# Emptying the banks of the products with V at once, and quantising the feed forward without GpSimd

## The diff under test

In attention the reading of a V bank and its normalisation are taken apart. At step 3 ScalarE takes the logarithms of both banks ahead of the step's exponentials, and VectorE copies both banks into an SBUF tile (`avs`) ahead of its maximum; with these four done the banks may be written again, so the products with V run one in every step from step 3 on. The reciprocal is one exponential over 128 rows at step 4, and the multiplication one instruction over 128 rows at step 6. Both rows of the maxima are copied by ScalarE (before: one by VectorE, one by ScalarE). The fourth band product of a period moves from step 12 to 15, the exponential of the band values is cut in four pieces at steps 0, 2, 6 and 7 (before two, at 6 and 8), and the sums of the weights' absolute values come one step later.

In the feed forward VectorE scales all hidden values itself, straight from the PSUM bank that holds the scales, and the copy of that bank by ScalarE and GpSimd's part are gone. Quantisation of a block is done within the first four steps of the next, with two parts of f2 in each of those, and half of the second eight parts of f2 follow in steps 4 to 7. The last normalisation moves from VectorE to ScalarE (scale and bias of an activation), and the store of block 2 stands behind the last loads of w2.

```diff
 W_PB = 13
+F_STEPS = (9, 10, 12, 15)
+E_STEPS = (0, 2, 6, 7)
 NPT = 16
...
     def av_items(self, g):
         n, i = g // 16, g % 16
-        out = []
-        if i == 5 and n < NP:
-            out = [16 * n, 16 * n + 1]
-        elif i == 6 and n < NP:
-            out = [16 * n + 2, 16 * n + 3]
-        elif i >= 7 and n < NP:
-            out = [g - 3]
-        elif i <= 2 and n:
-            out = [g - 3]
-        return out
+        if i >= 3:
+            return [g - 3] if n < NP else []
+        return [g - 3] if n else []
     def av_parts(self, b, u):
     def p2_free(self, e, k):
         if k >= 2:
             e.wait_ge(self.sem["p2_act"], k - 1)
-        if k - 2 in self.m_slots:
-            e.wait_ge(self.sem["m_dve"], self.m_slots[k - 2] + 1)
     def pe_p1(self, e, g):
...
             if i == 0 and n:
-                e.wait_ge(s["nrm"], 2 * n - 1 + hp)
+                e.wait_ge(s["ln"], 2 * n - 1 + hp)
+                e.wait_ge(s["cx"], 2 * n - 1 + hp)
             e.wait_ge(s["p2_act"], self.k_s[a, hp] + 1)
...
         e.wait_ge(s["p2"], k + 1)
-        q = self.qmt(m, 1)
-        e.activation(self.qm[0:2, q:q + 512], self.p2(k)[0:2, :], AF.Copy).then_inc(s["p2_act"], 1)
+        q = self.qmt(m, 0)
+        e.activation(self.qm[64:66, q:q + 512], self.p2(k)[64:66, :], AF.Copy)
+        e.activation(self.qm[0:2, q + 512:q + 1024], self.p2(k)[0:2, :], AF.Copy).then_inc(s["p2_act"], 1)
     def act_exp(self, e, g, hp):
         s, k, x = self.sem, self.k_s[g, hp], 2 * g + hp
-    def act_e(self, e, n, hp):
-        s = self.sem
-        if hp == 0 and n >= 2:
+    def act_e(self, e, n, q):
+        s = self.sem
+        if q == 0 and n >= 2:
             e.wait_ge(s["u_out"], 32 * (n - 1))
-        e.wait_ge(s["eb"], 2 * n + hp + 1)
-        o = (n % 2 * 2 + hp) * 4 * WIN
-        e.activation(self.pw[:, o:o + 4 * WIN], self.sraw[:, o:o + 4 * WIN], AF.Exp).then_inc(s["pw"], 1)
-    def act_norm(self, e, n, hp):
+        e.wait_ge(s["eb"], 2 * n + q // 2 + 1)
+        o = (n % 2 * 8 + 2 * q) * WIN
+        e.activation(self.pw[:, o:o + 2 * WIN], self.sraw[:, o:o + 2 * WIN], AF.Exp).then_inc(s["pw"], 1)
+    def act_ln(self, e, n, hp):
         s = self.sem
         c, d = slice(64 - 64 * hp, 128 - 64 * hp), slice(64 * hp, 64 * hp + 64)
         e.wait_ge(s["ctx"], 2 * n + hp + 1)
         if n:
-            e.wait_ge(s["nrm"], 2 * n - 1 + hp)
-        e.activation(self.lnt[c, :], self.av(hp)[c, :], AF.Ln).then_inc(s["ln"], 1)
-        e.wait_ge(s["ln"], 2 * n + hp + 1)
-        e.activation(self.rc[d, :], self.lnt[c, :], AF.Exp, scale=-1.0).then_inc(s["rc"], 1)
+            e.wait_ge(s["rc"], n)
+        e.activation(self.lnt[d, :], self.av(hp)[c, :], AF.Ln).then_inc(s["ln"], 1)
+    def act_rc(self, e, n):
+        s = self.sem
+        if n:
+            e.wait_ge(s["nrm"], n)
+        e.wait_ge(s["ln"], 2 * n + 2)
+        e.activation(self.rc[:, :], self.lnt[:, :], AF.Exp, scale=-1.0).then_inc(s["rc"], 1)
     def act_abs(self, e, i):
         s = self.sem
         self.act_m(e, 0)
         for g in range(NG):
             n, i = g // 16, g % 16
+            if i == 3 and n:
+                self.act_ln(e, n - 1, 0)
+                self.act_ln(e, n - 1, 1)
             self.act_exp(e, g, 0)
-            if i == 3 and n:
-                self.act_norm(e, n - 1, 0)
             self.act_exp(e, g, 1)
-            w = self.abs_tile(g - 3)
+            if i == 4 and n:
+                self.act_rc(e, n - 1)
+            w = self.abs_tile(g - 4)
             if w is not None and w % 2 == 0:
                 self.act_abs(e, w)
-            if i == 3 and n:
-                self.act_norm(e, n - 1, 1)
             if self.f_at(g):
-                self.act_f(e, n + 3, i - 9)
-            if i in (6, 8):
-                self.act_e(e, n, i // 2 - 3)
+                self.act_f(e, n + 3, F_STEPS.index(i))
+            if i in E_STEPS:
+                self.act_e(e, n, E_STEPS.index(i))
             if self.m_at(g):
                 self.act_m(e, n + 1)
             if self.w_at(g):
...
-    def dve_mrow(self, e, m):
-        s, k = self.sem, self.k_m[m]
-        e.wait_ge(s["p2"], k + 1)
-        q = self.qmt(m, 0)
-        e.tensor_copy(self.qm[64:66, q:q + 512], self.p2(k)[64:66, :]).then_inc(s["m_dve"], 1)
-    def dve_normalise(self, e, n, hp):
+    def dve_ctx(self, e, n, hp):
         s = self.sem
         d = slice(64 * hp, 64 * hp + 64)
-        e.wait_ge(s["rc"], 2 * n + hp + 1)
+        if n and hp == 0:
+            e.wait_ge(s["nrm"], n)
+        e.wait_ge(s["ctx"], 2 * n + hp + 1)
+        e.tensor_copy(self.avs[d, :], self.av(hp)[d, :]).then_inc(s["cx"], 1)
+    def dve_normalise(self, e, n):
+        s = self.sem
+        e.wait_ge(s["rc"], n + 1)
+        e.wait_ge(s["cx"], 2 * n + 2)
         q0 = (n % 8) * S + (n // 8) * 512
-        e.tensor_mul(self.qt[d, q0:q0 + 512], self.av(hp)[d, :], self.rc[d, :]).then_inc(s["nrm"], 1)
+        e.tensor_mul(self.qt[:, q0:q0 + 512], self.avs[:, :], self.rc[:, :]).then_inc(s["nrm"], 1)
     def dve_abs(self, e, i):
         s = self.sem
...
             self.dve_v(e, 23 + 2 * (g - 16))
-            if g == 17:
-                self.dve_mrow(e, 0)
         self.dve_v(e, 30)
         self.dve_v(e, 31)
         for g in range(NG):
             n, i = g // 16, g % 16
-            if i == 14 and n + 1 < NP:
-                self.dve_mrow(e, n + 1)
+            if i == 3 and n:
+                self.dve_ctx(e, n - 1, 0)
+                self.dve_ctx(e, n - 1, 1)
             if g + LEAD in (24 * 16, 25 * 16):
                 self.dve_edge(e, (g + LEAD) // 16, 3, 160)
             if g + LEAD < NG:
                 self.dve_max(e, g + LEAD)
                 if (g + LEAD) % 16 == 15:
                     self.dve_m(e, (g + LEAD) // 16)
-            if i == 4 and n:
-                self.dve_normalise(e, n - 1, 0)
-                self.dve_normalise(e, n - 1, 1)
-            w = self.abs_tile(g - 3)
+            if i == 6 and n:
+                self.dve_normalise(e, n - 1)
+            w = self.abs_tile(g - 4)
             if w is not None and w % 2 == 1:
                 self.dve_abs(e, w)
             if g == 16 * W_PB + 6:
...
             e.dma_start(out=self.out_d[r:r + 128, :], in_=self.yt(b, tl)).then_inc(s["out%d" % tl], 16)
     def sp_ffn(self, e):
             if b == 4:
                 e.wait_ge(s["f1"], 4 * HC)
                 self.sp_y(e, 3)
-            for q in range(16 * (b - 1) + 6, 16 * (b - 1) + 11):
+            for q in range(16 * (b - 1) + 6, 16 * (b - 1) + 10):
                 self.sp_w2(e, q)
-            if b >= 2:
+            if b >= 2 and b < 4:
                 self.sp_out(e, b - 2)
-                if b < 4:
-                    self.sp_y(e, b - 1)
-            for q in range(16 * (b - 1) + 11, 16 * b + 6):
+                self.sp_y(e, b - 1)
+            for q in range(16 * (b - 1) + 10, 16 * b + 6):
                 if q < 64:
                     self.sp_w2(e, q)
+        self.sp_out(e, 2)
         self.sp_out(e, 3)
         for tl in range(4):
             e.wait_ge(s["out%d" % tl], 64)
         m.then_inc(s["hal_ps"], 1)
         for b in range(4):
             for j in range(8):
-                if b and j == 7:
-                    self.pe_f2(e, b - 1, 0, 7)
                 for c in range(4):
                     self.pe_f1(e, b * HC + 4 * j + c)
-                if b and j < 7:
-                    self.pe_f2(e, b - 1, 0, j)
-            for j in range(8):
+                if b and j < 4:
+                    self.pe_f2(e, b - 1, 0, 2 * j)
+                    self.pe_f2(e, b - 1, 0, 2 * j + 1)
+                elif b:
+                    self.pe_f2(e, b - 1, 1, j - 4)
+            for j in range(4, 8):
                 if b:
                     self.pe_f2(e, b - 1, 1, j)
-                if j == 4:
+                if j == 5:
                     self.pe_scale2a(e, b)
-                if j == 5:
+                if j == 6:
                     self.pe_scale2b(e, b)
         for hf in range(2):
             for j in range(8):
...
                     self.act_hab(e, b, j - 1)
-                if b >= 2 and j == 3:
+                if b >= 2 and j == 0:
                     self.act_sd2(e, b - 2)
+                if b >= 2 and j == 1:
+                    self.act_norm2(e, b - 2)
             self.act_silu(e, b, 7)
             self.act_hab(e, b, 7)
-            self.act_scb(e, b)
         for b in (2, 3):
...
-    def act_scb(self, e, b):
-        s = self.sem
-        e.wait_ge(s["s2_ps"], b + 1)
-        if b:
-            e.wait_ge(s["qp"], 28 * b)
-        e.activation(self.s2c[:, :], self.psm[:, :], AF.Copy).then_inc(s["scb"], 1)
-    def gp_ffn(self, e):
-        s = self.sem
-        for b in range(4):
-            e.wait_ge(s["scb"], b + 1)
-            for hc in range(4, HC, 2):
-                h = self.h2[:, hc * 512:(hc + 2) * 512].rearrange("p (c t) -> p c t", t=512)
```

(103 more changed lines are left out.)

## The computation

```python
# attention: 16 heads of 64, S = 2048, with relative positions clipped to +-32
scores = (einsum('bihd,bjhd->bhij', Q, K) + einsum('bihd,ijd->bhij', Q, rel_k)) / sqrt(64)
attn = softmax(scores)
ctx = einsum('bhij,bjhd->bihd', attn, V) + einsum('bhij,ijd->bihd', attn, rel_v)
x = layernorm(x + ctx @ Wo.T + b_o)
# feed forward: hidden size 4096
def act_quant(x):                        # one scale for a token
    scale = 127 / clip(max(abs(x), axis=-1), 1e-5)
    return clip(round(x * scale), -128, 127) / scale
def bit_linear(x, w): return act_quant(x) @ weight_quant(w).T     # weights -1, 0, 1 times a scale
h = silu(depthwise_conv1d(bit_linear(x, w1), conv_w, conv_b))     # width 3 over the tokens
x = layernorm(x + bit_linear(h, w2))
```

## The kernel as it stood

| what | before |
|---|---|
| time, median of 3 runs (lowest to highest) | 2168.81 us (2164.5 to 2172.82) |
| the profiled execution's own time, and the span of its slowest core | 2168.95 us, 2167.3 us |
| busy in the span: PE, DVE, ACT, POOL | 1679.3, 1478.6, 1037.4, 646.3 us |
| share of the chain that ended last: PE, DVE, issue, ACT, DMA | 47%, 19%, 12%, 9%, 8% |
| attention, 1160 to 1240 us: PE, DVE, ACT, POOL busy of 80 us, granted clock | 68.86, 58.52, 58.93, 51.41 us, 0.96 |
| feed forward, 1900 to 2050 us: PE, DVE, ACT, POOL busy of 150 us, granted clock | 121.94, 105.76, 57.99, 37.05 us, 0.91 |
| last stretch, 2050 to 2168 us: PE, DVE, ACT, POOL busy of 118 us, granted clock | 83.57, 70.07, 4.54, 39.22 us, 0.90 |

### One profiled run, no edit

How to read it: one execution, slowest core, us unless ns; L and a number is a source line. 1 busy time by engine, 2 the same in 40 slices (tenths; PEclk the granted TensorE clock), 3 DMA queues, 4 the chain that set the end, 5 groups by cost and what they waited for, 6 DMA issues and landing times.

```text
span 2167.3 us, 31357 instructions; the slowest of 8 cores (2143.8 to 2167.3 us)
## 1 busy us (share of the span) xinstructions
PE 1679.3 (77%) x8450; PEld 752.2 (35%) x8450; DVE 1478.6 (68%) x1968; ACT 1037.4 (48%) x1681; POOL 646.3 (30%) x551
## 2 busy tenths in 40 slices
PE   4999677777788888888888887653756888888876
PEld 1434333333333343443443433222222333333332
DVE  7238677767677777777777772886557677676693
ACT  0100367667677777777777765000542524425400
POOL 3001011111111266666666631221006032060070
PEclk9999899989998999999999998875978999999998
DMA  9947677867766588888878745544000010310323
GB/s 153 205 126 188 184 161 166 160 177 144 181 164 178 125 197 179 187 204 193 181 198 196 174 113 129 183 145 160 1 1 10 21 49 20 98 44 20 108 86 102
DMA packets 268110, 287.93 MB, mean 133 GB/s; under 512 B 168809, under 2 KB 213866, under 8 KB 267434
## 3 DMA queue, kind: packets, MB, share of 16 engines
q1 hardware_dynamic: 237866, 239.79, 43.2%
q0 software_dynamic: 30080, 46.15, 11.2%
HBM read 200.59 MB, written 76.09 MB: 128 GB/s over the span
## 4 chain that ended last, share of the span: by engine, by line
PE 47%; DVE 19%; issue 12%; ACT 9%; DMA 8%; SPq 2%; POOL 1%; DVEq 0%; ACTq 0%; POOLq 0%
PE pss L620 9%; PE pss L600 7%; PE pss L1247 5%; PE pss L1266 5%; PE psm L643 4%; PE psc L643 4%; DVE xq L1471 3%; DMA wst<-w_in 3%; PE pss L433 3%; DVE mxc L797 3%; ACT pt L726 2%; DMA u_d<-pw 2%; ACT h L1335 2%; ACT hab L1399 2%; SPq L1048 1%
## 5 line engine op out<-in xcount | busy, mean ns | idle before, releaser
L726 ACT ACTIVATE pt<-pss 128x512 bf16<-128x512 f32 x1024 | 565.1, 597 | 269.1 <-PE pss L620 154.2
L797 DVE TENSOR_REDUCE mxc<-pss 128x1 f32<-128x1024 f32 x512 | 619.3, 1218 | 87.0 <-PE pss L600 84.4
L620 PE MATMUL pss<-qm,kb 128*128 128x512 bf16 x1024 | 375.4, 392 | 172.7 <-ACT pt L726 90.9
L1247 PE MATMUL pss<-xqt,w1q 128*128 128x512 bf16 x1024 | 264.2, 417 | 106.9 <-DVE h L1383 106.9
L600 PE MATMUL pss<-kb,qm 128*128 128x512 bf16 x1024 | 329.3, 393 | 1.2 <-DVE mxc L797 1.0
L1433 POOL TENSOR_TENSOR h<-h,s2c 128x1024 f32<-128x1024 f32 x56 | 150.3, 2720 | 473.0 <-ACT s2c L1424 473.0
L1328 ACT ACTIVATE h<-pss,cb,cw 128x512 f32<-128x512 f32 x128 | 98.9, 779 | 288.6 <-PE pss L1247 274.2
L620 PEld LDWEIGHTS pss<-qm,kb 128*128 128x128 bf16 x1024 | 100.3, 99 | 382.9 <-issue 342.3
L1266 PE MATMUL pss<-w2s,xq 128*128 128x512 fp8e4 x768 | 216.6, 392 | 19.4 <-DVE xq L1471 9.1
L796 DVE COPY sraw<-pss 128x192 f32<-128x192 f32 (+1 forms) x288 | 95.2, 330 | 183.6 <-PE pss L605 101.3
L643 PE MATMUL psc<-pt,vb 128*128 128x512 bf16 (+3 forms) x696 | 208.3, 346 | 11.0 <-DMA vb<-v_d 8.5
(11 more groups left out here) (160 smaller groups left out, 2300.0 us busy)
## 6 DMA issues: line engine op xcount, KB each, us to landing
wst<-w_in SPq DMA_DIRECT2D x128, 512.0 KB, 6.0
kb<-k_d SPq DMA_DIRECT2D x64, 256.0 KB, 4.3
w2s<-w2q_d SPq DMA_DIRECT2D x64, 256.0 KB, 2.7
f_d<-fbuf POOLq DMA_DIRECT2D x64, 192.0 KB, 4.8
cbuf<-f_d POOLq DMA_DIRECT2D x64, 192.0 KB, 4.7
u_d<-pw SPq DMA_DIRECT2D x64, 192.0 KB, 5.1
xr<-x_in SPq DMA_DIRECT2D x16, 512.0 KB, 3.8
x_d<-xr SPq DMA_DIRECT2D x16, 512.0 KB, 2.6
```

Source lines behind the costliest of these rows:

```text
L620: x = e.matmul(o, self.kb[:, kt:kt + 128], self.qm[:, q:q + 512], start=True, stop=not near)
L726: e.activation(self.pt[:, x % NPT * 512:x % NPT * 512 + 512], self.p2(k), AF.Exp).then_inc(s["p2_act"], 1)
L797: e.reduce_max(self.mxc[:, c:c + 1], self.pss[g % 2][:, :], axis=AX).then_inc(s["mx"], 1)
L1247: m = e.matmul(self.f1bank(f), self.w1q[:, kc * DH + hc * 128: kc * DH + hc * 128 + 128], self.xqt[:, kc * S + b * 512: kc * S + b * 512 + ...
```

## Forecast, written ahead of the run

Attention was taken as bound by TensorE and the in-order waits around it, the feed forward by the order of VectorE's work. 2169 - 48 (attention) - 20 (feed forward with last stretch) = 2101 us, range 2065 to 2150.

## Measured

The edit saved 5.6% of the run time.

The changed kernel takes 2046.88 us in the median (2035.44 to 2050.45), the kernel before 2166.65 us on the same chips: a ratio of 0.9437 (0.939 to 0.9485), 120 us less. Ratios and medians here leave out executions in which the TensorE of one die, or of both, ran at a lower granted clock than in the others.

A forecast was written before the change was run, and what follows sets the result against it.

The forecast's parts named there:

- 1 us in each of 31 bank changes: Attention, change of V banks: TensorE goes on after two logarithms and two copies, gaining 1 us each time.
- Half of the 59 us: Attention: half of TensorE's 47.1 + 12.2 us wait for the two copies of the rows of maxima is taken back.
- Some 0.4 us a period: Attention, step 0: first band exponential piece waits for GpSimd's addition after step 15's band product; a loss of 12 us.
- the two conditions that I had named for a slower kernel: ScalarE held 2 us or more each period at step 0; blocks' first four steps 5 us longer; near 2185 us, slower 0.07.
- The end of a block loses some 3 us: Feed forward: a block's end shortens by some 3 us, its start waits no longer; 9 us over three blocks.
- VectorE's sum hardly grows: Feed forward: 14 more scalings cost 17 us a block; faster roundings and scalings return about 13, the leaving normalisation 3.
- The last stretch, 11 us: After the last block's scales: scaling and rounding end some 5 us sooner; the store no longer delaying the w2 load gives 6.

The follow-up runs named there:

- the stand-in: Changed kernel plus GpSimd multiplying a constant tile into an unread scratch tile, 28 times a block, beside VectorE's scalings and roundings: 2053.7 us, ratio 0.9522.

## Looking back

### Why the time fell by more than was forecast

The main cause is the separated reading of the two V banks, with the products with V in every step from step 3 on. With the old change of banks put back alone, and all else of the change kept, the kernel took 2126.80 us against 2046.88: 80 us of the 120 by the medians, 92 by the ratios (0.9864 against 0.9437). The forecast of 2101 us gave this 31 us. The second cause is the packing of the quantisation into four steps: with it undone three blocks took 33 us more.

- **The gain of the bank change, "1 us in each of 31 bank changes".** This is the term that failed. With the old change put back attention took 86 us more, 2.8 us a period. TensorE stood 53 of them: its waits of 1.50, 0.85 and 0.27 us at steps 3 to 5 are gone, as ScalarE now has two logarithms ahead of the step's exponentials where it had two logarithms and two exponentials among them, and as the products with V fill each step rather than come in pairs at 5 and 6. The other 33 us are TensorE's busy time for the same matmuls, at a granted clock of 0.95 in place of 0.98; the prediction had no term for that. The waits stood in the timeline of the kernel before (1.50, 0.85, 0.27 and 0.35 us in one period, the first two in nearly every one), and I took a number below half of their sum.
- **"Half of the 59 us" that TensorE waited for the rows of the maxima.** About right: with the rows split between VectorE and ScalarE again the kernel was 29 us slower by the ratios (18 by the medians), and TensorE waited 48.8 us for VectorE's copy. With both on ScalarE the wait is 0.78 us a period.
- **"Some 0.4 us a period" lost at step 0 to GpSimd's late addition.** The mechanism was right, its size not, by more than four times. ScalarE waits 69.7 us in 29 periods, TensorE 1.6 to 3.1 us in each of 30, 55.6 us in all, where I had 12. One of the two conditions that I had named for a slower kernel, ScalarE held there for 2 us or more in every period, came about (2.4 us), and attention still gained. If the gains measured singly add up, which no run tests, they are 86 + 27 = 113 us in attention; attention became 74 us shorter, so the remainder of the change cost it about 40 us. That the band pieces at steps 15 and 0 are what costs is read from the waits and was not run alone. In all, 48 us were forecast for attention and 74 measured.
- **"The end of a block loses some 3 us", that is, three blocks become 9 us shorter.** They became 24 us shorter, 21 as a mean of the cores. With scaling and rounding spread over eight steps again, and GpSimd still out, the blocks took 141.3, 153.5 and 153.6 us, longer than before the change (140.0, 149.3, 150.3); packed into four steps they take 132.5, 140.4 and 142.3. VectorE works 104 us of a block in either order. Packing moves half of the second eight parts of f2 among the steps, so the transposition of the maximum (VectorE's wait 0.99 us, not 4.77) and the eviction of f2 come sooner. TensorE's granted clock was 0.95 packed and 0.91 spread, and 8 us of its busy time in a block go with that; why the clock differs is not shown.
- **"VectorE's sum hardly grows", as slower work beside GpSimd goes while 14 more scalings come.** Right: 103.9 and 103.8 us busy in two blocks, before 104.4 and 105.9. A scaling fell from 2.25 to 1.17 us, a rounding of 2.6 us beside GpSimd to 0.65.
- **The last stretch, 11 us.** It gave 24.8 on the slowest core and 20 as a mean of the cores. Scaling and rounding end 33.7 us after the scales rather than 46.2, 12.5 us where I had 5, although I had both the fast and the slow durations in hand. Between the evictions of the last two halves 8.5 us went, where I had 6; 5.36 of them were TensorE's wait for a w2 load that stood behind the store, 1.4 to 5.4 us on the eight cores; no run put the store back alone. Another 4.5 us lie between the last rounding and the eviction of the first half, 8.4 us before and 3.9 after.

It is luck that the forecast for attention missed by no more than 26 us: the gain of the bank change was too small by 55 us and the loss to the late addition by 44, and the two errors cancelled for the most part.

A rival that I had named after seeing the traces, the sums of the weights' absolute values one step later, explains nothing in the changed kernel: with these sums put back one step it took 2040.3 us. In the kernel before, the same shift alone shortened periods 1 to 13 by 1 us each; its times were too scattered for a verdict. Why periods 1 to 13 gained 3.6 us each and periods 14 to 28 only 0.9 stays partly open. The bank change accounts for about 2.6 in both (35.5 against 32.9 us with the old one put back, and 34.3 against 31.6); the rest of the change gave 1.0 us in the first group (36.5 to 35.5) and cost 1.8 us in the second (32.5 to 34.3), and no run tells what in it differs between the two.

### What to carry to other kernels

When a PSUM bank must be reused, first free it (here 1.2 us of logarithms on ScalarE and, beside them, 1.4 us of copies on VectorE for two banks), and do the arithmetic afterwards from SBUF; price such a change by the sum of the waits that stand at that point in one period (2.4 to 3.0 us here, where the change brought 2.8), not by a share of them. Look at the granted clock too: about a third of what this change brought was busy time. A piece of work moved off an engine's busy stretch should be checked for what feeds it: here a product moved three steps later, and its consumer moved six steps earlier, now meet in a 1.75 us wait each period. And where one engine paces a loop with the same work in either order, look at what another engine's queue puts ahead of the hand-over at the end of the block.

### What the hardware showed that I had not expected

TensorE's busy time was not fixed by its work. About 4780 matmuls of attention were busy for 863 us before, 866 us with the old change of banks put back, and 833 us in the changed kernel, at granted clocks of 0.95, 0.95 and 0.98; TensorE stood 192, 201 and 148 us in these stretches. What sets the clock is not shown, and standing alone does not: as a mean of the eight cores the kernel with the old bank change stood 203 us at 0.95 to 0.97, the kernel before 189 us at 0.95 to 0.96.

Beside GpSimd a VectorE instruction is slowed or not according to where its operands lie. The scaling of 128x1024 with both inputs in SBUF took 2.30 us beside GpSimd in the median; with the scales in PSUM it took 1.21 us, and the same 1.21 us with 112 multiplications put on GpSimd beside it. The rounding, one SBUF input in float32 and bfloat16 out, took 0.64 to 0.69 us alone, up to 2.91 us beside the old GpSimd work, and up to 1.53 us beside the stand-in. The Trainium skill, page "SBUF — State Buffer", section "SBUF: two separate sides", says that VectorE contends with GpSimd for a shared port pair in a 2-port performance mode or with two SBUF inputs, the latter against a GpSimd instruction that reads SBUF; the scalings agree (1.21 us with a PSUM input, in company or alone), and the roundings, which pass the same 1024 elements in about half the time of a scaling, fit the first case. In the kernel before, the convolution's additions of 128x4, with two SBUF inputs, took 0.17 us alone and 0.26 to 2.4 us in four that ran beside GpSimd, so the loss is a wait and not a slower pace. The passes that read PSUM took 0.73 to 0.75 us in company and alone. Why the old GpSimd work slowed a rounding by up to 2.2 us and the stand-in by up to 0.85 is not settled; in both the loss stays below the length of one GpSimd instruction (2.79 us in the median for the old ones, which read two tiles, and 1.04 for the stand-in's, which read one small constant tile).
